# Causal attention with a planned order of work: five slots of probabilities in place of four

**Profile.** One profiled execution on the slowest core, in us unless ns is written; L12 is line 12 of the kernel. 1 busy time (PEld: TensorE's weight loads), 2 busy tenths in 40 slices (PEclk: granted clock), 3 DMA queues, 4 the chain that ended last, 5 costly groups with the idle time before them and its releaser, 6 DMA issues.

```text
span 1631.4 us, 35911 instructions
## 1 busy us (share of the span) xinstructions
PE 1515.6 (93%) x14514; PEld 529.4 (32%) x14514; DVE 1394.4 (85%) x1733; ACT 1220.8 (75%) x2448; POOL 102.2 (6%) x165
## 2 busy tenths in 40 slices
PE   5999888889898999999899999999999999999997
PEld 3556422223232232232233323233333323232333
DVE  6533578989999999999999999999899898989773
ACT  4440145758687887888798989989898888888775
POOL 0000020100000000000000000000000000001112
PEclk9999757989999999999999999999999999999999
DMA  4887200000000000000000000000100101010000
GB/s 131 186 187 189 95 11 7 10 6 7 6 7 1 7 7 1 7 7 1 6 1 7 2 7 2 6 7 2 32 3 5 32 7 32 2 32 2 28 27 28
DMA packets 49966, 46.64 MB, mean 29 GB/s; under 512 B 7558, under 2 KB 49416, under 8 KB 49800
## 3 DMA queue, kind: packets, MB, share of 16 engines
q1 hardware_dynamic: 48570, 43.21, 10.4%
q10 hardware_dynamic: 1234, 1.13, 0.2%
HBM read 27.28 MB, written 16.78 MB: 27 GB/s over the span
## 4 chain that ended last, share of the span: by engine, by line
PE 60%; DVE 21%; ACT 5%; issue 2%; POOL 0%; POOLq 0%; ACTq 0%
PE acc L944 26%; DVE maxes L1018 20%; PE s L927 15%; PE s L904 15%; ACT probs L983 5%; PE s L908 3%; PE s L917 2%; DVE mrows L1050 1%; DVE o_t L1056 0%; DVE negmax L1039 0%; DVE mparts L1045 0%; DVE mparts L1044 0%; POOL probs L1001 0%; DVE l_rec L1060 0%; DVE on L1069 0%
## 5 line engine op out<-in xcount | busy, mean ns | idle before, releaser
L983 ACT ACTIVATE probs<-s 128x512 f32<-128x512 f32 (+3 forms) x2304 | 1164.7, 559 | 268.0 <-PE s L927 230.4
L1018 DVE TENSOR_REDUCE maxes<-s 128x2 f32<-128x1024 f32 (+3 forms) x1152 | 1219.3, 1120 | 66.9 <-PE s L908 52.7
L944 PE MATMUL acc<-probs,v_sb 128*17 128x256 f32 (+2 forms) x8704 | 661.5, 384 | 0.8 <-DVE o_t L1056 0.5
L904 PE MATMUL s<-k_st,q_st 48*128 48x512 f16 (+3 forms) x2304 | 436.5, 374 | 41.9 <-DVE maxes L1018 35.3
L927 PE MATMUL s<-q_st,k_st 50*128 50x512 f16 (+3 forms) x2304 | 435.3, 371 | 43.1 <-ACT probs L983 39.3
L904 PEld LDWEIGHTS s<-k_st,q_st 48*128 48x128 f16 x2304 | 125.0, 93 | 437.0 <-issue 431.5
L944 PEld LDWEIGHTS acc<-probs,v_sb 128*17 128x17 f32 x8704 | 154.3, 96 | 261.9 <-issue 224.0
L927 PEld LDWEIGHTS s<-q_st,k_st 50*128 50x128 f16 x2304 | 111.9, 93 | 249.1 <-ACT probs L983 184.8
L1001 POOL TENSOR_SCALAR_AFFINE_SELECT probs<-probs 128x512 f32<-128x512 f32 x128 | 81.4, 636 | 823.0 <-ACT probs L983 823.0
L908 PE MATMUL s<-mask,ident_b 128*128 128x128 bf16 x512 | 77.1, 235 | 0.0
L754 PE MATMUL qk_ps<-xnT,wqkv 128*128 128x512 f32 x128 | 63.6, 651 | 6.3 <-DVE stage L691 6.3
(11 more groups left out here) (80 smaller groups left out, 329.7 us busy)
## 6 DMA issues: line engine op xcount, KB each, us to landing
x_sb<-in_x SPq DMA_DIRECT2D x16, 512.0 KB, 4.5
qk_parts<-stage SPq DMA_DIRECT2D x32, 256.0 KB, 3.4
k_st<-qk_parts SPq DMA_DIRECT2D x48, 128.0 KB, 5.2
q_st<-qk_parts SPq DMA_DIRECT2D x192, 32.0 KB
rest_scratch<-x_sb SPq DMA_DIRECT2D x8, 512.0 KB, 3.0
rest<-rest_scratch SPq DMA_DIRECT2D x8, 512.0 KB, 4.0
out<-rest SPq DMA_DIRECT2D x32, 128.0 KB, 1.7
q_st<-mrows SPq DMA_DIRECT2D x64, 4.0 KB
```

Of the source, the lines that this page charges most:

```text
L904: last = mm(s1[:, slot + par, 0:n], q_at(SK, par, m, r, t * P, P), k_at(SK, par, 2 * g + r, at, n), start=True, stop=kc is not None)
L944: last = mm(acc[32 * j:32 * j + VW, a:b], v_sb[:, kc * NT + i, g * J + j, :], probs[:, mu % PROBS, j, a:b], start=(pos == 0 and a == q0), ...
L983: nc.scalar.activation(probs[:, mu % PROBS, j, q0:CH], s2[:, e % SCORE_BANKS, q0:CH], ACT.Exp, scale=scale).then_inc(exp_done, 1)
L1018: v.tensor_reduce(out=dst, in_=s1[:, slot:slot + 2, 0:n], axis=AX.X, op=ALU.max).then_inc(s1_read, 1)
```

**Timings so far.**

| | before |
|---|---|
| median of 3 runs | 1630.97 us (1625.84 to 1634.05) |
| profiled execution, its time | 1633.17 us |
| profiled execution, its span | 1631.4 us |
| TensorE busy | 1515.6 us (93%) |
| VectorE busy | 1394.4 us (85%) |
| ScalarE busy | 1220.8 us (75%) |
| chain that ended last | TensorE 60%, VectorE 21%, ScalarE 5% |

**Computes.**

```python
xn = _layernorm(x)
q, k, v = split_heads(split(xn @ w_qkv, 3))          # 16 heads of 16
scores = einsum('bhqd,bhkd->bhqk', q, k) * scale
scores = where(causal, scores, -inf)
weights = softmax(scores)
out = einsum('bhqk,bhkd->bhqd', weights, v)
x = x + out @ w_out + ffn(xn)
```

**Patch.**

`PROBS` goes from 4 to 5. The slots are 8 KB a partition each.

```diff
-PROBS = 4
+PROBS = 5
```

**Estimate beforehand.** VectorE was taken as the limit up to about 1100 us, TensorE after. Gains of 4 to 6 and 2 to 3 us, less 1.1, were summed to about 6 us off 1631: 1626 us, range 1611 to 1639.

**Effect.** New time over old: 1.0074, so slower.

| | before | after |
|---|---|---|
| median | 1632.15 us (7 runs, 1625.84 to 1634.87) | 1643.44 us (7 runs, 1640.44 to 1648.16) |
| ratio to before | | 1.0074, 95% interval 1.0057 to 1.0091 |
| span of the profiled execution | 1631.4 us | 1641.7 us |
| TensorE, VectorE, ScalarE busy | 1515.6, 1394.4, 1220.8 us | 1516.0, 1397.8, 1220.6 us |

The busy times hardly differ; the 11 us are idle time. The granted clock is not the reason: at a mean clock of 0.971 to 0.972 the change took 1640.4 and 1643.4 us, and the kernel before, in later runs with clocks on record, 1628.3 to 1633.8 us. These are the stretches of the kernel after that answer to the earlier trace rows: time of the stretch, then TensorE's matmuls, its weight loads, VectorE, ScalarE, GpSimd, and last the granted clock, DMA share and GB/s.

The account below looks back on a forecast made before the run.

Parts of the forecast that it names:

- What bounds the kernel: Whole kernel: VectorE sets the pace up to about 1100 us, TensorE after it (195.58 and 194.02 of 200 us busy).
- More to put into the gaps: TensorE's gaps: one more weighing held back can fill them; in saturated stretches the plan weighs one step later, same rate.
- The waits: TensorE's waits for ScalarE (39.3 us) and VectorE (35.3 us): 2 to 3 us of the 39.3 filled after 1100 us.
- Joined halves: TensorE's weighings: 20 to 30 more joined pairs out of 512 steps, 0.20 us saved each, 4 to 6 us gained.
- The other side: TensorE's weighings: 100 more pairs done apart at 0.20 us each, 1651 us; slower by over 0.5% had chance 0.16.
- a weighing left over at the end: End of the kernel: up to one more weighing remains to be done, 1.1 us set against the gain.

**Why the prediction was wrong.**

**The main cause.** The attention runs as 32 items, each of 512 queries and four heads. In them TensorE computes scores in pairs for ScalarE's exponentials, in between the scores of later items for VectorE (units), and weighs the values with the probabilities in halves. Their order is fixed by a simulation when the program is built (the plan), and the constant that was changed is a threshold in it too: it raised, from three to four, the number of steps that must be waiting before a ready weighing goes ahead of the next scores or unit on its own account. With that one threshold put back to three, and the fifth slot kept, the kernel took 1631.4 us, as before; with it at four it took 1643.4 us. Held back for longer, the weighings leave TensorE standing where it could have weighed (43.0 us before, 66.4 us after, in items 16 to 29, from 947 us on), and then go as two joined halves between two score pairs (50 times before, 97 times after).

The score pairs are then 1.32 us apart, while ScalarE has finished two exponentials in 1.08 us (four in 2.16 us): it runs dry for 0.29 us after every four. As a pair can start only when ScalarE has at most one exponential left, a later pair doesn't win that back. ScalarE's idle time ahead of pairs that come behind two or more halves grew by 15.5 us (38.8 to 54.3) and fell by 4.5 us ahead of all others, and the items took 10.9 us longer. By an estimate from the pattern, 47 more such places at 0.24 us (2.45 us for four against 2.21) make 11.3 us. That it comes so close is in part luck: 2.5 of the 10.9 us lie in two items in which the clock fell once, and with the threshold raised from item 16 on alone 46 more places went with just 8.6 us more idle time.

What was shown by putting the threshold back is that the order costs the 11 us; that the joined halves do it and not the standing ahead of them is read from the traces, and no run has one without the other.

**What bounds the kernel: half right.** I said that VectorE sets the pace up to about 1100 us and TensorE after it, as it was busy in 195.58 of 200 us. The first half held for this change: up to 947 us the changed order costs nothing. It isn't the whole story there, as a rule that lets a ready weighing go where TensorE would stand 0.3 us or more gained 5.6 us against the kernel before in items 3 to 15 with five slots. The second half of the statement didn't hold. TensorE's work from 947 us on got 7.7 us shorter through joined halves, and the time 10.9 us longer, which can't be where TensorE is the limit alone. There TensorE and ScalarE are tied (a cycle of unit, scores and half takes 1.10 us on TensorE when nothing holds it up, two exponentials 1.11 us on ScalarE), with VectorE close behind (581.6 us busy of the 656, ScalarE 570.0), so the order in which TensorE feeds the others counts, and its own busy time is a poor guide. The Trainium skill, page "Perfetto Trace Analysis", says ahead of its first section that matmul busy time is a bad measure of how close a kernel is to its roofline, as matmuls are pipelined. This trace agrees: 634.6 us busy of the 656 us between 947 and 1603, where the usual start-to-start times add up to 606.2 us.

**More to put into the gaps: the step that failed.** I argued that one more weighing in reserve could only fill gaps, and that in a saturated stretch the plan does the same one step later, at the same rate. In the middle of an item that is so: the lag doesn't grow there. At the ends and beginnings of items, where there are gaps, the reserve isn't used to fill them. Below the threshold the plan weighs only when the half ends before the next scores or unit could start, or 0.6 us before ScalarE runs dry. A higher threshold means more waiting (66.4 us against 43.0), and more often both halves at once when it is reached (97 times against 50), and the kernel got 11 us slower where I had 6 us gained. That reading was to be had from the rule in the code around the change: in it the constant limits how long a ready weighing is held, and supplies nothing. The plan's own simulated end says as much, 1461.4 us before and 1473.4 us after.

**The waits: little missing, but read from the wrong row.** I took the 39.3 and 35.3 us that TensorE's matmuls waited for ScalarE and VectorE as all that was missing, and counted on 2 to 3 us of the first being filled. It grew to 42.2 us, and the second went to 32.4. The change shows in the wait of the weight loads ahead of the scores for ScalarE, 184.8 us before and 227.4 us after.

**Joined halves: sign of the term right for TensorE, wrong for the kernel.** I counted 20 to 30 more joined pairs, at 0.20 us saved each, as 4 to 6 us gained. There were 50 more (90 and 140 in all), and each does save about 0.20 us of TensorE's time. But 47 of the 50 lie in items 16 to 29, and in the regular stretch at the end of item 19 such a place costs ScalarE 0.24 us. So the term that I put at 4 to 6 us gained is, by this reading, where the loss sits.

**The other side.** I named as the way to a slower kernel that more halves would be done apart, at a time of 1651 us. Slower it was, at 1643.4 us and above my range of 1611 to 1639, but for the opposite reason: more were joined. (My terms add up to 1624.6 us and not to the 1626 I gave. Of the 1.1 us that I set against the gain for a weighing left over at the end, at most 0.2 us show: from item 30 on the kernel took 28.4 us before and 28.6 after.)

**What to carry to other kernels.**

A deeper buffer is two things in a planned kernel: room, and a limit that the scheduling rule reads. Change them apart; here the room alone gave 1631.4 us, as before, the higher limit on top of it 1643.4 us, and both with a rule that lets ready work go where TensorE would stand for 0.3 us gave 1617.3 us. The same rule with four slots took 1639.7 us, so it is no gain by itself. Where a schedule is simulated when the program is built, read the simulation's own end first: here it said 12.0 us more for a change that cost 11.3. Where several engines are tied, look for regular gaps in the timeline of each of them, and ask of every merged piece of work how long it keeps the feeding engine from the next one: merging saved 0.20 us on TensorE and cost 0.24 us on ScalarE in the stretch where it was a regular pattern.

**What the runs showed of the hardware.**

A fall of TensorE's clock has a price that the same order shows. Two kernels issue the same work in the same order up to item 16: the change, and the change with a rule from item 16 on that lets a ready weighing go where TensorE would stand 0.3 us or more. In the profiled execution of the first the clock did not fall in items 8 to 15; in that of the second it was at half (1.2 GHz in place of 2.4) for 20.5 us:

```profile
439.50:946.30 506.80, 476.58 (x5028) 149.67 (x5024) 496.81 (x517) 429.53 (x833) 25.25 (x40) 1.00 0.02 5
```

```profile
436.70:948.50 511.80, 483.48 (x5028) 149.99 (x5024) 497.44 (x517) 429.67 (x832) 25.35 (x40) 0.98 0.02 5
```

These items took 5.0 us longer, about a quarter of the time at half clock. In four kernels that have the old order there, with 3.4 to 6.8 us at half, they took 507.7 to 508.8 us.

A new order can bring such falls. With four slots and that rule throughout, the granted clock fell to half for 3.4 or 6.8 us in six places between 443 and 823 us, 34 us in all, each 2.5 to 4.4 us after the start of an item (443.2, 490.9, 603.6, 668.4, 736.7 and 811.8 us); the kernel before has one such fall in this stretch, of 3.4 us. Three stretches of the first, from just ahead of one fall into it, and then one within another:

```profile
440.00:443.00 3.00, 1.97 (x18) 0.67 (x18) 3.00 (x4) 2.90 (x7) 0.84 (x2) 1.00 0.00 0
...
443.00:447.00 4.00, 4.00 (x42) 1.14 (x34) 3.07 (x4) 1.99 (x8) 2.13 (x4) 0.52 0.01 2
...
604.00:610.00 6.00, 6.00 (x50) 1.43 (x46) 4.05 (x5) 2.76 (x9) 1.97 (x4) 0.50 0.00 0
```

TensorE had been busy for only 1.97 of 3 us ahead of the fall, as it waited for ScalarE at the thin steps on the diagonal, which have fewer queries (0.69 and 0.34 us). That alone doesn't explain the fall, as the kernel before shows nearly the same in its own first steps of that item and keeps its clock:

```profile
440.00:443.00 3.00, 2.02 (x20) 0.63 (x18) 3.00 (x4) 2.91 (x7) 0.64 (x1) 1.00 0.02 6
```

At half the clock TensorE is busy all the time, and VectorE and ScalarE have less to do (3.07 and 1.99 of 4 us). That the rule, by doing weighings earlier, emptied the store that such places need is my reading, and no run isolated it. In its favour, a mean of 1.71 steps have their scores issued and are not weighed yet in items 3 to 15 with four slots and the rule, 2.10 in the kernel before and 2.15 with five slots and the rule. The same rule with five slots has two falls in the stretch, at 539.8 and 597.8 us, 3.4 us each, and items 3 to 15 took 683.7 us there against 697.9 us with four slots. By the price above the clock would make about 7 of these 14.2 us, an estimate from 34 against 6.8 us at half; no run parts the two. The Trainium skill, page "TensorE: Matmul & The Clock Gate", section "HAM oscillation — how this bites in real kernels", tells of a kernel whose clock falls at each wait for a DMA and which pays for it each time; the six falls with four slots repeat in a like manner, though none here follows a wait for a DMA.
